# Layer norms and residuals tile by tile in a two-layer perceiver block: own PSUM banks for each tile's product

**Trace summary.** How to read it: one execution, slowest core, us unless ns; L and a number is a source line. 1 busy time by engine, 2 the same in 40 slices (tenths; PEclk the granted TensorE clock), 3 DMA queues, 4 the chain that set the end, 5 groups by cost and what they waited for, 6 DMA issues and landing times.

```text
span 892.1 us, 20057 instructions
## 1 busy us (share of the span) xinstructions
PE 839.7 (94%) x7916; PEld 681.3 (76%) x7916; DVE 508.0 (57%) x1181; ACT 413.1 (46%) x821; POOL 105.5 (12%) x102
## 2 busy tenths in 40 slices
PE   5999999999889798999999999999989999779997
PEld 3788788888748697888888888887369967568885
DVE  4777877787643655555555555554355631675332
ACT  3757566676640223445545454443455641422221
POOL 2333311340000440000000000000011000400200
PEclk9999999999999799999999999999999999989999
DMA  7446644476090000023123213004516668213860
GB/s 297 188 155 213 236 178 167 150 258 202 4 397 1 2 4 1 22 121 141 55 88 141 87 54 141 0 0 155 222 48 233 238 237 342 85 35 158 369 296 25
DMA packets 25867, 128.14 MB, mean 144 GB/s; under 512 B 2360, under 2 KB 8272, under 8 KB 21712
## 3 DMA queue, kind: packets, MB, share of 16 engines
q1 hardware_dynamic: 24624, 111.51, 33.4%
q0 software_dynamic: 1184, 15.77, 4.3%
HBM read 126.75 MB, written 0.52 MB: 143 GB/s over the span
## 4 chain that ended last, share of the span: by engine, by line
PE 82%; DVE 7%; DMA 4%; issue 2%; ACT 2%; SPq 1%; POOL 1%; DVEq 0%; ACTq 0%
PE PS L387 13%; PE PS L388 12%; PE PS L389 12%; PE PS L396 5%; PE PS L697 4%; PE PS L947 3%; DMA arena<-in_bias 3%; PE PS L1149 3%; PE PS L820 3%; PE PS L966 3%; PE PS L1161 3%; PE PS L709 3%; PE PS L686 3%; PE PS L935 2%; PE PS L920 2%
## 5 line engine op out<-in xcount | busy, mean ns | idle before, releaser
L1329 ACT CAST w_h<-arena 128x768 fp32r<-128x768 f32 x64 | 53.4, 835 | 124.8 <-PE PS L389 124.8
L1689 DVE TENSOR_TENSOR w_l<-arena,w_h 128x768 fp32r<-128x768 f32 x64 | 61.2, 957 | 87.0 <-ACT w_h L1329 87.0
L387 PE MATMUL PS<-xnT_h,w_h 128*128 128x512 f32 x256 | 99.7, 390 | 0.8 <-DVE xnT_l L381 0.8
L389 PE MATMUL PS<-xnT_h,w_l 128*128 128x512 f32 x256 | 99.6, 389 | 0.0
L388 PE MATMUL PS<-xnT_l,w_h 128*128 128x512 f32 x256 | 99.6, 389 | 0.0
L1527 DVE CUSTOM_DVE_ANT_0 arena<-PS,arena 128x512 f32<-128x512 f32 x128 | 86.9, 714 | 20.7 <-PE PS L686 18.7
L1229 ACT ACTIVATE arena<-arena 128x1024 f32<-128x1024 f32 x64 | 73.5, 1150 | 9.9 <-DVE arena L1527 9.8
L697 PE MATMUL PS<-consts,arena 128*128 128x128 f32 x512 | 68.3, 277 | 0.7 <-ACT arena L1234 0.4
L697 PEld LDWEIGHTS PS<-consts,arena 128*128 128x128 f32 x512 | 55.9, 141 | 10.5 <-issue 3.6
L1696 DVE TENSOR_TENSOR arena<-PS,arena 128x512 f32<-128x512 f32 x64 | 44.3, 691 | 29.1 <-PE PS L389 27.3
L387 PEld LDWEIGHTS PS<-xnT_h,w_h 128*128 128x128 f32 x256 | 48.0, 188 | 11.2 <-DVE xnT_l L381 1.2
(11 more groups left out here) (301 smaller groups left out, 1763.2 us busy)
## 6 DMA issues: line engine op xcount, KB each, us to landing
arena<-in_bias SPq DMA_DIRECT2D x64, 512.0 KB, 4.2
arena<-in_wall SPq DMA_DIRECT2D x8, 3072.0 KB, 9.9
arena<-in_wf SPq DMA_DIRECT2D x8, 2052.0 KB, 11.2
hT<-in_ctxT SPq DMA_DIRECT2D x12, 1024.0 KB, 6.4
arena<-in_ctxT SPq DMA_DIRECT2D x4, 1024.0 KB, 6.3
arena<-in_ctxG SPq DMA_DIRECT2D x4, 1024.0 KB, 4.8
hT<-in_ctxG SPq DMA_DIRECT2D x4, 1024.0 KB, 4.8
arena<-in_w SPq DMA_DIRECT2D x2, 1024.0 KB, 6.2
```

The costliest lines, as they stand in the source:

```text
L387: pe.matmul(out, a[0], b[0], start=start, stop=False)
L389: return pe.matmul(out, a[1], b[0], start=False, stop=stop)
L1329: act.copy(w_h[:, s % 4, :], stage[s // 8 % 2][:, s % 8, :]).then_inc(sem("c_wh"), 1)
L1689: dve.tensor_tensor(w_l[:, s % 4, :], stage[s // 8 % 2][:, s % 8, :], wide(w_h[:, s % 4, :]), ALU.subtract).then_inc(sem("c_wl"), 1)
```

**Old kernel.**

| what | value |
|---|---|
| time, median of 3 | 893.88 us (893.82 to 894.35) |
| profiled execution: time | 893.96 us |
| profiled execution: span | 892.1 us |
| granted TensorE clock, mean | 0.987 of full speed |
| PE busy (94% of the span) | 839.7 us, 7916 instructions |
| DVE busy (57%) | 508.0 us, 1181 instructions |
| ACT busy (46%) | 413.1 us, 821 instructions |
| chain that ended last | PE 82%, DVE 7%, DMA 4% |

**Task.**

```python
x = x + L0_xattn(_layernorm(x), ctx, bias)   # inside: two more layer norms, and a GELU MLP between them
x = x + L0_attn(_layernorm(x))               # delta rule over chunks of 64 tokens, then @ Wr.T
x = x + L0_ffn(_layernorm(x))                # sum over 8 experts of (silu(x@wg) * (x@wu)) @ wd
x = x + L1_xattn(_layernorm(x), ctx)         # ... @ Wout + bout
x = x + L1_attn(_layernorm(x))               # attention + projection, plus a layer norm of its input
x = x + L1_ffn(_layernorm(x))                # one expert of 8 for each token

# the end of L0_xattn
x = x_q + o @ Wo.T
h = gelu(layer_norm(x, g1, be1) @ W1.T + b1)
x = x + h @ W2.T + b2
return layer_norm(x, g2, be2)
```

**Modification.** At seven norms (numbers 2, 3, 4, 5, 6, 7 and 9) the residual, the statistics, the root and the scaling go token tile by token tile. `tile_mm` puts each tile's product in a PSUM bank of its own and signals each tile. The transposes of the last tile go to two banks of their own, so the first three tiles are copied out of PSUM while the last is still under way; ScalarE copies the first three tiles of both chunks and the last tile of one, VectorE the last tile of the other. The numbers of warming matmuls change: some now stand between the transposes of the tiles. At the end of the dense experts the two copies ahead of the transposes no longer follow each other, and the transposes go tile by tile.

```diff
+    tiled_norms = (2, 3, 4, 5, 6, 7, 9)
+
+    def std_before(k):
+        return sum(NT if j in tiled_norms else 1 for j in range(1, k))
+
+    def tile_std(act, k, t):
+
+        act.wait_ge(sem("ln_var"), NT * (k - 1) + t + 2)
+        act.activation(std[:, t:t + 1], mv[:, t, 1:2], ACT.Sqrt, bias=eps).then_inc(sem("ln_std"), 1)
+
+    def tile_var(dve, ch, t, src):
+        ch.step(dve.bn_stats(stats[:, t, :], src[:, t, :]))
+        dve.bn_aggr(mv[:, t, :], stats[:, t, :]).then_inc(sem("ln_var"), 1)
+
+    def tile_inverse(dve, ch, k, t):
+        dve.wait_ge(sem("ln_std"), std_before(k) + t + 1)
+        ch.step(dve.reciprocal(rstd[:, t:t + 1], std[:, t:t + 1]))
+
+    def tile_norm(dve, ch, k, t, src, dst):
+        tile_inverse(dve, ch, k, t)
+        dve.tensor_scalar(dst[:, t, :], src[:, t, :], mv[:, t, 0:1], rstd[:, t:t + 1], ALU.subtract, ALU.mult)\
+           .then_inc(sem("tr_src"), 1)
+
+    def residual_norm(dve, ch, k, s, b0, res, dst, normed):
+
+        for t in range(NT):
+            dve.wait_ge(s, t + 1)
+            ch.step(dve.tensor_tensor(dst[:, t, :], PS[:, b0[t], 0:D], res[:, t, :], ALU.add))
+            tile_var(dve, ch, t, dst)
+            if t:
+                tile_norm(dve, ch, k, t - 1, dst, normed)
+        tile_norm(dve, ch, k, NT - 1, dst, normed)
+
+    def tile_bank_of(b0, t):
+
+        return (b0, t * P) if t < NT - 1 else (b0 + KC, 0)
+
+    def turn_tiles(pe, k, src, b0, between=0):
+        for t in range(NT):
+            pe.wait_ge(sem("tr_src"), NT * (k - 1) + t + 1)
+            b, at = tile_bank_of(b0, t)
+            for kc in range(KC):
+                last = pe.transpose(PS[:, b + kc, at:at + P], src[:, t, kc * P:(kc + 1) * P], C("ident"))
+            if t >= NT - 2:
+                last.then_inc(sem("tr_ps"), 1)
+            if t < NT - 1:
+                warm(pe, b0 + KC, between)
+
+    FEW = (NT - 1) * P
+
+    def turned_act(act, k, dst, b0, affine=False):
+        def move(out, src, kc):
+            if affine:
+                return act.activation(out, src, ACT.Identity, scale=cols[:, kc:kc + 1], bias=cols[:, 2 + kc:3 + kc])
+            return act.copy(out, src)
+
+        act.wait_ge(sem("tr_ps"), 2 * k - 1)
+        for kc in range(KC):
+            move(dst[:, kc, 0:FEW], PS[:, b0 + kc, 0:FEW], kc)
+        act.wait_ge(sem("tr_ps"), 2 * k)
+        move(dst[:, 1, FEW:], PS[:, b0 + KC + 1, 0:P], 1).then_inc(sem("tr_sb"), 1)
+
+    def turned_dve(dve, k, dst, b0, affine=False):
+        dve.wait_ge(sem("tr_ps"), 2 * k)
+        if affine:
+            dve.tensor_scalar(dst[:, 0, FEW:], PS[:, b0 + KC, 0:P], cols[:, 0:1], cols[:, 2:3], ALU.mult,
+                              ALU.add).then_inc(sem("tr_sb"), 1)
+        else:
+            dve.tensor_copy(dst[:, 0, FEW:], PS[:, b0 + KC, 0:P]).then_inc(sem("tr_sb"), 1)
+
     def split_act(act, k, b0=0):
+        for part in range(2):
+            act.wait_ge(sem("tr_ps"), 2 * k - 1 + part)
+            tk = slice(FEW, TOK) if part else slice(0, FEW)
+            for kc in range(KC):
+                act.copy(xnT_h[:, kc, tk], PS[:, b0 + KC * part + kc, 0:tk.stop - tk.start]).then_inc(sem("tr_h"), 1)
+
+    def split_dve(dve, b0=0):
+        for part in range(2):
+            tk = slice(FEW, TOK) if part else slice(0, FEW)
+            for kc in range(KC):
+                dve.wait_ge(sem("tr_h"), KC * part + kc + 1)
+                dve.tensor_tensor(xnT_l[:, kc, tk], PS[:, b0 + KC * part + kc, 0:tk.stop - tk.start],
+                                  wide(xnT_h[:, kc, tk]), ALU.subtract).then_inc(sem("tr_l"), 1)
 
...
+    def tile_mm(pe, lhsT, rhs, b0, s):
+
+        kk = lhsT.shape[1]
+        for t in range(NT):
+            for k in range(kk):
+                last = pe.matmul(PS[:, b0 + t, 0:D], lhsT[:, k, t * P:(t + 1) * P], rhs[:, k, :],
+                                 start=k == 0, stop=k == kk - 1)
+            last.then_inc(s, 1)
 
...
-            tok_mm(pe, aT, wo0, 0, sem("a2_o"))
-            warm(pe, 3, 5)
-            tr_pe(pe, 2, tmp_tok, 4)
+            tile_mm(pe, aT, wo0, 0, sem("a2_o"))
+            turn_tiles(pe, 2, tmp_tok, 4, between=2)
...
-            tok_mm(pe, hT, w2_0, 4, sem("a2_y"))
-            warm(pe, 7, 17)
-
-
-            tr_pe(pe, 3, xn_tok)
+            tile_mm(pe, hT, w2_0, 4, sem("a2_y"))
+
+
+            turn_tiles(pe, 3, xn_tok, 0, between=3)
...
-            tok_mm(pe, aT, wr, 2, sem("b_out"))
-            warm(pe, 7, 6)
-
-
-            tr_pe(pe, 6, xn_tok)
-            warm(pe, 7, 4)
-            pe.wait_ge(sem("tr_l"), 2)
+            tile_mm(pe, aT, wr, 4, sem("b_out"))
+
+
+            turn_tiles(pe, 6, xn_tok, 0, between=2)
+            warm(pe, 7, 2)
+            pe.wait_ge(sem("tr_l"), 2 * KC)
+
+            c_banks = (6, 7, 4, 5)
...
-            warm(pe, 3, 1)
-            for kc in range(KC):
-                pe.wait_ge(sem("c_turn"), kc + 1)
-                for t in range(NT):
-                    last = pe.transpose(PS[:, 6 + t // 2, (t % 2) * D + kc * P:(t % 2) * D + (kc + 1) * P],
-                                        aT[:, kc, t * P:(t + 1) * P], C("ident"))
-                    if kc == 1 and t % 2:
-                        last.then_inc(sem("c_y"), 1)
-            warm(pe, 3, 9)
-
-
-            tr_pe(pe, 7, xn_tok)
             warm(pe, 3, 2)
+            pe.wait_ge(sem("c_turn"), KC)
+            for t in range(NT):
+                for kc in range(KC):
+                    last = pe.transpose(PS[:, c_banks[t], kc * P:(kc + 1) * P], aT[:, kc, t * P:(t + 1) * P], C("ident"))
+                last.then_inc(sem("c_y"), 1)
+            warm(pe, 3, 3)
+
+
+            turn_tiles(pe, 7, xn_tok, 0, between=2)
...
-            tok_mm(pe, hT, wo1, 2, sem("d_out"))
-            warm(pe, 7, 6)
-
-
-            tr_pe(pe, 8, xn_tok)
-            warm(pe, 2, 2)
+            tile_mm(pe, hT, wo1, 4, sem("d_out"))
+
+
+            turn_tiles(pe, 8, xn_tok, 0, between=2)
+            warm(pe, 7, 1)
...
-                    last = pe.matmul(PS[:, 4 + t // 2, (t % 2) * D:(t % 2 + 1) * D], aT[:, k, t * P:(t + 1) * P],
+                    last = pe.matmul(PS[:, 4 + t, 0:D], aT[:, k, t * P:(t + 1) * P],
                                      wproj[:, k], start=k == 0, stop=k == KC - 1)
-                if t % 2:
-                    last.then_inc(sem("e_out"), 1)
-
-
-            warm(pe, 6, 6)
-            tr_pe(pe, 9, xn_tok)
-            warm(pe, 7, 2)
+                last.then_inc(sem("e_out"), 1)
+
+
+            turn_tiles(pe, 9, xn_tok, 0, between=2)
+            warm(pe, 7, 1)
...
-            ln_act(act, 2)
-            tr_act(act, 2, xnT, 4, affine=True)
+            for t in range(NT):
+                tile_std(act, 2, t)
+            turned_act(act, 2, xnT, 4, affine=True)
...
-            ln_act(act, 3)
-
-
-            ln_act(act, 4)
-            tr_act(act, 3, xnT)
+            for t in range(NT):
+                for n in range(2):
+                    act.wait_ge(sem("ln_var"), NT * 2 + 2 * t + n + 2)
+                    act.activation(std[:, t:t + 1], mv[:, t, 1:2], ACT.Sqrt, bias=eps).then_inc(sem("ln_std"), 1)
+            turned_act(act, 3, xnT, 0)
...
-            act.wait_ge(sem("c_turn"), 1)
             act.copy(aT[:, 1], bank(5)).then_inc(sem("c_turn"), 1)
...
-            for i in range(2):
-                dve.wait_ge(sem("a2_o"), i + 1)
-                ch.step(dve.tensor_tensor(two(y_tok, i), bank(i), two(xn_tok, i), ALU.add))
-                ln_stats(dve, ch, y_tok, (2 * i, 2 * i + 1))
-            ln_dve(dve, ch, 2, y_tok, tmp_tok, sem("tr_src"))
+            residual_norm(dve, ch, 2, sem("a2_o"), (0, 1, 2, 3), xn_tok, y_tok, tmp_tok)
             dve.wait_ge(sem("in_vecs"), 32)
-            tr_dve(dve, 2, xnT, 4, affine=True)
+            turned_dve(dve, 2, xnT, 4, affine=True)
...
-            for i in range(2):
-                dve.wait_ge(sem("a2_y"), i + 1)
-                ch.step(dve.tensor_tensor(two(tmp_tok, i), bank(4 + i), two(y_tok, i), ALU.add))
-                ln_stats(dve, ch, tmp_tok, (2 * i, 2 * i + 1))
-
-            ch.sync()
             for t in range(NT):
-                dve.bn_aggr(mv[:, t, :], stats[:, t, :]).then_inc(sem("ln_var"), 1)
-            dve.wait_ge(sem("ln_var"), 3 * NT + 1)
-            for t in range(NT):
-                ch.add(dve.scalar_tensor_tensor(y_tok[:, t, :], tmp_tok[:, t, :], mv[:, t, 0:1], vecs[:, V_G2, :],
-                                                ALU.subtract, ALU.mult))
-            dve.wait_ge(sem("ln_std"), 3)
-            ch.step(dve.reciprocal(rstd, std))
-            for t in range(NT):
-                ch.add(dve.scalar_tensor_tensor(x_tok[:, t, :], y_tok[:, t, :], rstd[:, t:t + 1], x_tok[:, t, :],
-                                                ALU.mult, ALU.add))
+                dve.wait_ge(sem("a2_y"), t + 1)
+                ch.step(dve.tensor_tensor(tmp_tok[:, t, :], PS[:, 4 + t, 0:D], y_tok[:, t, :], ALU.add))
+                tile_var(dve, ch, t, tmp_tok)
```

(85 more changed lines are left out.)

**Predicted.** The prediction took TensorE's wait for the serial norm chain, hidden by warming matmuls, as the limit where the change acts. Terms -4.6 - 1.7 - 0.6 + 0.4 = -6.5 us, 0.6 kept back: 888.0 us, range 885.3 to 891.2.

**After the run.** Change in run time: -0.42%.

The changed kernel takes 890.51 us (median of 8 runs, 888.74 to 893.11) against 894.41 us before (8 runs beside it). The ratio is 0.9958, with a 95% interval of 0.9945 to 0.9971: 3.8 us faster (2.6 to 4.9).

A forecast was written before the change was run, and what follows sets the result against it.

The forecast's parts named there:

- the short products: Four other sites, 0.88 us of product a tile against VectorE's 1.6: overlap pays for extra operations, gain 0.2 us at three.
- the main site: Second norm of the first block, two norms in a row: gains most, 4.6 us.
- The double norm's size: Two norms in a row: chain 3.9 us a tile against 3.52 of product; wait 10.6 us becomes 6.0, gain 4.6.
- The norm ahead of the self-attention: Second layer, behind a long product: wait from product to next product falls from 5.2 to 3.5 us, gain 1.7.
- the table load: First norm of the block: the first tile's root waits for ScalarE's table, adding 0.4 us to the next product's start.
- 0.6 kept back: Whole kernel: 0.6 us of the gain held back for smaller operations costing more than their share.
- the last two terms: Short products and first norm's table load: -0.6 us at three sites, +0.4 us for the wait.
- The first two terms: Double norm and the norm before the second layer's attention: gains of 4.6 and 1.7 us by overlap.
- The way to the other side: Six sites: fewer warming matmuls idle TensorE, its clock halves, 2 us lost at each: 897 us; chance of slower 0.05.

**Why the prediction was right on the whole, and wrong at the short products.**

The forecast was 6 us faster (888.0 us, range 885.3 to 891.2); measured were 890.51 us against 894.41, a ratio of 0.9958 (0.9945 to 0.9971), near the slow end of the range. The direction, the main site and its mechanism were right; the forecast gain was half as large again as the measured one.

**The main cause.** The double norm is the two layer norms in a row at the end of the first block. Its chain on VectorE runs beside the 14.1 us product ahead of it instead of behind it. The stage from product to next product went from 24.70 to 20.51 us, and this alone is the measured gain, while the other five sites together bring nothing that can be measured: with that norm put back and the rest of the change left in, the kernel took 893.98 us against 894.02 (ratio 1.0001, 0.9985 to 1.0018). With VectorE made to wait there for the last tile's product, everything else as changed, the stage took 31.10 us and the kernel 901.82. So the banks, the shorter copies and the numbers of warming matmuls are no gain without the overlap. Of the 4.19 us, 3.90 were won between the product's start and the end of the last scaling; the tail behind it, to the next product, went from 1.26 to 0.97 us, and at most these 0.29 us can be theirs.

**The double norm's size: nearly right.** The prediction had a chain of about 3.9 us a tile against 3.52 us of product, and 6.0 us from the product's end to the next product instead of 10.6. The trace has a new tile every 3.91 us, and 6.4 us. The pace came out so well by luck: a tile's six wide operations took 2.66 us, where 2.37 were counted, and the estimate of 1.5 us for the rest was as much too high (1.25). The 0.4 us that were missed are mostly the start: VectorE begins 3.82 us after the product's start (273.14 less 269.32), where 3.52 were counted. Gain 4.19 instead of 4.6.

**The norm ahead of the self-attention: right mechanism, 0.36 us lost in the line.** This norm too stands behind a product of 14.1 us. Its stage went from 19.28 to 17.94 us, 1.34 instead of the forecast 1.7. The last tile's transposes stood behind two warming matmuls; without that pair the stage is 17.58 us, which is the forecast gain.

**The short products: a loss where a gain was forecast.** The prediction let three of these norms gain 0.2 us each. The stages of the norm ahead of the experts, the one behind them and norm 9, ahead of the mixture of experts, changed by -0.08, +0.37 and +0.20 us, together a loss of 0.49. Two tiles' worth of the residual took 0.69 us in one instruction, and takes 0.42 us each in two; two tiles' statistics 0.75 us, and now 0.43 each. From the first residual's start to the last scaling's end, the chain behind the experts needs 6.1 us (611.86 to 617.97), where it was 5.3 (615.73 to 621.06). The prediction held that the overlap pays for the extra operations, and a little more. Here the earlier start nearly pays: the chain starts 1.26 us after the last expert matmul instead of 1.93, but there is no product at this site, only transposes, and the two copies ahead of them now run side by side, so the 0.67 us are not shown to be the tile form's. And the tail from the last scaling to the next product grew from 1.19 to 1.45 us: the last tile was scaled at 617.97, but a warming pair, queued ahead of its transposes, ran from 617.79, and the transposes began at 618.65. The pair outlasted the wait it was to fill. Without that pair the stages at two of the three sites fell by 0.36 and 0.34 us, to 8.46 and 11.32 us, against 8.45 and 11.46 before the change.

Even then 0.14 us at most is gained there. At the norm ahead of the experts, which does stand behind a product, the overlap shows: the chain starts 0.86 us earlier, but it takes 0.49 us longer, and its tail 0.29. VectorE needs 1.51 us a tile and that product makes one in 0.9 us, so there is little to hide behind. At norm 9 the product waits for VectorE: it stands 1.46 us until VectorE has made its second half's input, and VectorE has no wait from there to the last scaling. Its chain takes 6.11 us, 6.13 before, and the 0.20 us lost come from the tail (1.44 us, 1.19 before).

The Trainium skill, "VectorE: DVE Perf Modes", in the section on the TRN2 errata, says that VectorE's instructions that read SBUF pay a fixed extra cost each, so that small tiles pay it each time, and gives (N+151)/0.96 ns for an fp32 tensor_tensor add. The trace agrees for the residual, one of whose two operands lies in PSUM: the formula makes 424 and 691 ns for 256 and 512 columns, and the rows have 0.42 and 0.69 us.

**Norm 2: the table load was seen, its price was not.** At the first norm inside the first block the prediction said that the first tile's root would wait for ScalarE's table, and added 0.4 us to the start of the next product. The wait was 1.06 us, and nothing else at the site made up for it: the stage lost 1.14 us (9.04 to 10.18). With the decay's exponentials moved behind the GELU, so that the table is there in time, the stage took 9.00 us, as before the change. The tile form brings nothing at this site, and the late table load costs 1.18 us, the 1.06 us of the wait and a little more.

The Trainium skill, "ScalarE: Activation LUTs", section "What ACT_TABLE_LOAD costs", gives about 1283 ns for a load and about 1380 ns of drain on top, 2.66 us in all for a switch to another set. The trace agrees on the load, 1.28 us, and not on the drain: the load begins as the exponentials end, and the first root follows 0.02 us behind the load. The measurement decides.

**The sum.** Forecast by sites: -4.6, -1.7, -0.6 and +0.4, with 0.6 kept back, -5.9 us. By the stages of the trace: -4.19, -1.34, +0.49 and +1.14, -3.90 us, and the times say 3.8. The step that failed is the last two terms, 1.8 us together: that at a short product the overlap more than pays for the extra operations, and that the wait for the table costs only 0.4 us. The first two terms were 0.8 us too large, and the 0.6 kept back covered most of that.

**The way to the other side did not come.** A granted clock cut in half by fewer warming matmuls was the strongest way to a slower kernel. (Its sum was wrong: 2 us lost at each of six sites on top of 888.0 us make about 900, not 897.) In the changed kernel the granted clock was 1.00 through the whole double norm, and TensorE never stood for more than 1 us there; at the other five sites it was 1.00 as well, save at norm 9, with 0.93 against 0.94 before. It did come in the kernel in which VectorE waited for the double norm's last tile: after a stretch of 4.1 us without work on TensorE the granted clock was 0.50 (1.2 GHz) for the next 12.9 us.

**What stays open.** With the two long-product norms alone tile by tile, the stages sum to 5.5 us of gain, but the kernel took 889.80 us against 894.02 (ratio 0.9959, 0.9944 to 0.9975), no more gain than the whole change. By the profiled spans of the same runs it is 4.85 us (medians 887.35 and 892.2), so some 0.3 us of the missing time lie outside the span; why is not known. The stages around the norms, in which the code is the same, differ by 0.7 to 1.5 us from run to run, and whether they take up the rest or the scatter hides it was not settled. So that leaving the other four norms as they were would be faster than the whole change is not shown. That the double norm gives the gain does not hang on this.

**What to carry to other kernels.**

Before cutting a chain into tiles, set two times per tile side by side: what the producer takes for one, and what the chain takes for one, with the fixed part of each small instruction counted as often as it is paid. Where they are close, or the producer is the slower, all but about one tile of the chain can be hidden, as behind the two long products here; where the producer is much faster, the cut buys little and each late resource (a table load, a warming instruction in an in-order queue) now stands in front of the first or the last tile instead of in a wait that was there anyway. Filler instructions belong only where the next useful one is known to come later than they end.

**What the runs showed of the hardware.**

- At half the width VectorE's instructions keep much of their time: 0.42 us for a residual of 256 columns and 0.69 for 512; a reciprocal of one column takes 0.13 to 0.17 us, one of four columns 0.18.
- With TensorE idle for 4.1 us the granted clock fell, and it stayed at 0.50 for 12.9 us although warming matmuls and transposes kept TensorE busy for 10.43 of them; each six of the warming records took 2.77 us there, and 1.46 at full clock.
- The stages of the norms repeat within 0.05 us from trace to trace where their code is the same, while whole runs of the kernel before scatter by 5 us on one chip (891.35 to 896.29). In the traces the differences lie mainly in the stage up to norm 2, in the delta rule and in the second cross attention (1.5, 1.0 and 0.7 us), not in the norms.
